# A convolution chain in three stages: half loads issued ahead of the last stage, its results evicted in groups, tables first, and one transfer per input strip

## The edit

Of each of the loads 0, 1 and 2 of the last stage the half of channels 0 to 127 is issued by ScalarE's queue during the last channels of the second stage, into parts of `graw` that are free by then; `graw` and `direct` get KH outermost, with the halves exchanged, and the slots another order. All five slots are filled before the first row set instead of three. Results are evicted three times per eight steps: positions 0 to 2 and 5 to 7 by ScalarE, 3 and 4 by VectorE, each group with neighbouring elements innermost. In the first stage ScalarE instead of VectorE rounds the tables, strip 1 of x is issued after the tables have landed, and a strip is one transfer of 64 rows of 16 KB to the lower or the upper 64 partitions instead of two transfers in rows of 512 bytes.

```diff
-        xs = n_.sbuf("xs", [128, 2, BLK_Y, HW])
+        xs = n_.sbuf("xs", [128, BLK_Y, W])
...
-                for f in range(HALVES):
-                    sp.dma_start(xs[64 * f:64 * f + D, u % 2],
-                                 x[:, u * BLK_Y:(u + 1) * BLK_Y, f * HW:(f + 1) * HW]).then_inc(x_loaded[u % 2], DMA)
+                first = u % 2 * 64
+                sp.dma_start(xs[first:first + D], x[:, u * BLK_Y:(u + 1) * BLK_Y, :]).then_inc(x_loaded[u % 2], DMA)
...
+            sp.wait_ge(loaded, 7 * DMA)
             load(1)
...
-            own, other = slice(64 * f, 64 * f + 64), slice(64 - 64 * f, 128 - 64 * f)
+            first = u % 2 * 64
+            own, other = slice(first, first + 64), slice(64 - first, 128 - first)
...
             for cut in range(CUTS):
                 split_hi(0, cut)
+            act.wait_ge(loaded, 7 * DMA)
+            for to, src, top in kinds:
+                act.copy(real(top), src).then_inc(high, 1)
+            act.copy(real(tap_tab[:]), tap_raw).then_inc(mixed, 1)
...
-            dve.wait_ge(loaded, 7 * DMA)
...
-            for to, src, top in kinds:
-                dve.tensor_copy(real(top), src).then_inc(high, 1)
+            for to in (filt_mov, wdw_mov):
+                dve.memset(to[:, C:], 0.0).then_inc(mixed, 1)
...
-            dve.tensor_copy(real(tap_tab[:]), tap_raw).then_inc(mixed, 1)
...
-    EARLY = BLK_X // LOAD + SLOTS - DIRECT // LOAD
+    EARLY = SLOTS
...
+    Y_GROUPS = ((0, HALO, 0), (HALO, 2, 1), (HALO + 2, BLK_X - HALO - 2, 0))
+    BY_ENGINE = [sum(1 for group in Y_GROUPS if group[2] == e) for e in range(2)]
+    FREE_EARLY, UP_TO_DIRECT, UP_TO_GRAW = 640, 256, 7264
...
+    TURN = (4, 1, 2, 3, 0)
+    AHEAD_AT = {C - 11: (0, C - 8, 0), C - 7: (1, C - 4, C), C - 5: (2, C - 4, C)}
...
-        graw = o.sbuf("graw", [128, SLOTS, KH, LOAD, TY - 1, TX])
+        graw = o.sbuf("graw", [128, KH, SLOTS, LOAD, TY - 1, TX])
...
-            return graw[:, i % SLOTS, :, l, :, c0:c0 + BX]
+            return graw[:, :, TURN[i % SLOTS], l, :, c0:c0 + BX]
...
+        def load_g(eng, i, f):
+            wait(eng, y_done, DIRECT + (i - SLOTS + 1) * LOAD if i >= SLOTS else 0)
+            ...
+                dst = graw[parity:128:2, KH - 1 - f, TURN[i % SLOTS]]
...
             for i in range(EARLY):
-                load_g(i)
+                for f in range(KH):
+                    if f or i >= len(AHEAD_AT):
+                        load_g(sp, i, f)
...
-                wait(pe, y_out[q % 2], (q - NB) // 2 + 1)
+                if q >= NB:
+                    r, xx = divmod(q, BLK_X)
+                    i = max(i for i, group in enumerate(Y_GROUPS) if group[0] <= xx)
+                    e = Y_GROUPS[i][2]
+                    pe.wait_ge(y_out[e], (r - 1) * BY_ENGINE[e] + sum(1 for group in Y_GROUPS[:i + 1] if group[2] == e))
...
+            for first, count, of in Y_GROUPS:
+                if of == e and xx == first + count - 1:
+                    eng.wait_ge(y_done, q + 1)
+                    wait(eng, y_stored[r % 2], DMA * (r // 2))
+                    at = (first - HALO) % BLK_X
+                    out = yb[r % 2 * D:(r % 2 + 1) * D].rearrange("p t (c x) -> p (t c) x", x=BLK_X)
+                    return y_ps[0:D, first:first + count, :].rearrange("p n a -> p a n"), out[:, :, at:at + count]
...
+                if c in AHEAD_AT:
+                    i, parts_h, parts_e = AHEAD_AT[c]
+                    for sem in g_stored:
+                        act.wait_ge(sem, G_DMAS * DMA * C // KH // 2 // G_PAIRS)
+                    act.wait_ge(h_lo, parts_h)
+                    wait(act, e_lo, parts_e)
+                    load_g(act, i, 0)
...
-                if q >= LAG and (q - LAG) % 2 == 0:
-                    src, dst = put_y(act, q - LAG)
+                group = put_y(act, q - LAG, 0) if q >= LAG else None
+                if group:
+                    src, dst = group
                     act.activation(dst, src, ACT.Identity, bias=bias[:, 0:1]).then_inc(y_out[0], 1)
```

More of the change, by code:

```diff
@@ L196, in conv_in_beside_composites @@
         cos_high, filt_high, wdw_high = spare[:, 0:COS], spare[:, COS:COS + C], spare[:, COS + C:COS + 2 * C]
+        kinds = ((cos_tab[:], cos_raw[:, 0:COS], cos_high), (filt_mov[:], filt_raw, filt_high),
+                 (wdw_mov[:], wdw_raw, wdw_high))
         h_view = h_dram.rearrange("g p y j b -> y p g (j b)")
@@ L319, in split_strip @@
             rows = slice(BLK_Y // 2 * top, BLK_Y // 2 * (top + 1))
-            eng.wait_ge(x_loaded[u % 2], (u // 2 + 1) * DMA * HALVES)
+            eng.wait_ge(x_loaded[u % 2], (u // 2 + 1) * DMA)
             wait(eng, mm_done, (u - 1) * SETS)
-            own, other = slice(64 * f, 64 * f + 64), slice(64 - 64 * f, 128 - 64 * f)
+            first = u % 2 * 64
+            own, other = slice(first, first + 64), slice(64 - first, 128 - first)
             blocks = xsplit[:, u % 2, f].rearrange("p b (r x) -> p r b x", x=BLK_X)
-            return (xs[own, u % 2, rows].rearrange("p r (b x) -> p r b x", x=BLK_X), blocks[own, rows],
+            return (xs[own, rows, f * HW:(f + 1) * HW].rearrange("p r (b x) -> p r b x", x=BLK_X), blocks[own, rows],
                     blocks[other, rows])
@@ L396, in on_vector @@
                 split_lo(0, cut)
-            dve.wait_ge(loaded, 7 * DMA)
-            cos_mov = cos_tab[:]
-            kinds = ((cos_mov, cos_raw[:, 0:COS], cos_high), (filt_mov[:], filt_raw, filt_high),
-                     (wdw_mov[:], wdw_raw, wdw_high))
-            for to, src, top in kinds:
-                dve.tensor_copy(real(top), src).then_inc(high, 1)
+            for to in (filt_mov, wdw_mov):
+                dve.memset(to[:, C:], 0.0).then_inc(mixed, 1)
             for k, (to, src, top) in enumerate(kinds):
@@ L408, in on_vector @@
                                          ).then_inc(mixed, 1)
-            dve.tensor_copy(real(tap_tab[:]), tap_raw).then_inc(mixed, 1)
-            for to in (filt_mov, wdw_mov):
-                dve.memset(to[:, C:], 0.0).then_inc(mixed, 1)
             for kind, a in steps:
@@ L489, in composites_applied_then_conv_out @@
     NB = 8
-    FREE_EARLY, UP_TO_DIRECT = 640, 7040
+    Y_GROUPS = ((0, HALO, 0), (HALO, 2, 1), (HALO + 2, BLK_X - HALO - 2, 0))
[3 more added lines that the diff above has]
+    AHEAD_AT = {C - 11: (0, C - 8, 0), C - 7: (1, C - 4, C), C - 5: (2, C - 4, C)}
     with ExitStack() as ctx:
@@ L507, in composites_applied_then_conv_out @@
         h_two = n.sbuf("h", [128, 2, BY, GRP, BX])
+        n.sbuf("up_to_direct", [128, UP_TO_DIRECT // 4])
         mem.close()
@@ L510, in composites_applied_then_conv_out @@
         ghi = o.sbuf("ghi", [128, HI_SLOTS, KH, TY - 1, BX])
-        graw = o.sbuf("graw", [128, SLOTS, KH, LOAD, TY - 1, TX])
-        o.sbuf("up_to_direct", [128, UP_TO_DIRECT // 4])
+        o.sbuf("up_to_graw", [128, UP_TO_GRAW // 4])
+        graw = o.sbuf("graw", [128, KH, SLOTS, LOAD, TY - 1, TX])
         direct = o.sbuf("direct", [128, KH, DIRECT, TY - 1, TX])
@@ L554, in load_h @@
                           h_dram[k].rearrange("p y j b -> p (y j b)")).then_inc(h_loaded[k % H_SLOTS], DMA)
+        def load_g(eng, i, f):
+            wait(eng, y_done, DIRECT + (i - SLOTS + 1) * LOAD if i >= SLOTS else 0)
+            px = (DIRECT + i * LOAD + FIRST_PX) % PX
+            for parity in range(2):
+                at = (px + parity * SHIFT) % PX
+                chans = g_dram[f * 128:(f + 1) * 128].rearrange("(i o) p t -> o i p t", o=2)[parity]
+                dst = graw[parity:128:2, KH - 1 - f, TURN[i % SLOTS]]
+                if i < LOADS - 1:
+                    eng.dma_start(dst.rearrange("p l t c -> p l (t c)"), chans[:, at:at + LOAD, :]
+                                  ).then_inc(gelu_loaded[i % SLOTS], DMA)
+                    continue
+                for l in range(LOAD):
+                    eng.dma_start(dst[:, l].rearrange("p t c -> p (t c)"), chans[:, at + l, :]
+                                  ).then_inc(last_loaded[l], DMA)
         def on_sync(sp):
@@ L561, in store_g @@
                     first = FIRST_DIRECT[parity]
-                    sp.dma_start(direct[c:c + 1, f].rearrange("o l t c -> o l (t c)"),
+                    sp.dma_start(direct[c:c + 1, KH - 1 - f].rearrange("o l t c -> o l (t c)"),
                                  g[first:first + DIRECT, p % G_PAIRS, parity, 0:BY].rearrange("l t c -> l (t c)")
@@ L568, in store_g @@
                                      ).then_inc(g_stored[p % G_PAIRS], DMA)
[L570 to L585, removed]
             def store_y(r):
-                for done in y_out:
-                    sp.wait_ge(done, (r + 1) * BLK_X // 2)
+                for done, count in zip(y_out, BY_ENGINE):
+                    sp.wait_ge(done, (r + 1) * count)
                 sp.dma_start(y.rearrange("d (t s) w -> d t s w", s=BLK_Y)[:, :, r, :], yb[r % 2 * D:(r % 2 + 1) * D]
@@ L679, in on_tensor, with put_y @@
```

(12 more changed lines are left out.)

## The program it belongs to

```python
x = conv1x1(x, w_in) + b_in                       # 64 -> 256 channels
xp = x.reshape(B, C, H // P, P, W // P, P).transpose(0, 1, 2, 4, 3, 5)
xf = jnp.fft.rfft2(xp) * fft_filter               # per 8 x 8 patch
x = jnp.fft.irfft2(xf, s=(P, P))  # back to (B, C, H, W)
x = depthwise_conv7x7(x, w_dw) + b_dw
x = gelu(x, approximate=False)
return conv1x1(x, w_out) + b_out                  # 256 -> 64 channels
```

## Where the time went without the edit

| what | value |
|---|---|
| measured, median of 3 runs | 1270.42 us (1269.94 to 1273.09) |
| the profiled execution's own time | 1263.81 us |
| its span on the slowest core | 1261.4 us |
| busy share: TensorE, VectorE, ScalarE | 90%, 74%, 59% |
| moved by DMA over the span | 320.27 MB, mean 254 GB/s |
| granted TensorE clock, mean of that core | 0.979 |
| L750, rounding one position on ScalarE, 128 x 1024 | 1056 ns each |
| L351 on ScalarE, 128 x 512, written in pairs | 621 to 622 ns each |
| six matmuls of one step of the last stage (L679) | 1.62 to 1.64 us in the chain |

### Profiler output for the unedited kernel

How to read it: one execution, slowest core, us unless ns; L and a number is a source line. 1 busy time by engine, 2 the same in 40 slices (tenths; PEclk the granted TensorE clock), 3 DMA queues, 4 the chain that set the end, 5 groups by cost and what they waited for, 6 DMA issues and landing times.

```text
span 1261.4 us, 31816 instructions; the slowest of 8 cores (1258.6 to 1261.4 us)
## 1 busy us (share of the span) xinstructions
PE 1138.0 (90%) x13072; PEld 1020.6 (81%) x13072; DVE 930.8 (74%) x1279; ACT 739.0 (59%) x1006; POOL 28.0 (2%) x77
## 2 busy tenths in 40 slices
PE   2999988989969999999999999999999788887776
PEld 2998988989869999999999999999999633333332
DVE  4767776776766777777677777777777499998886
ACT  2656665656654555555555455555545388887775
POOL 0000000000020000000000000000000000000000
PEclk8998998999989999999999999999999899999999
DMA  9599999999988778778778877788786599999994
GB/s 201 137 258 282 293 257 298 243 296 279 301 259 260 237 232 250 238 226 246 240 238 230 250 238 236 237 241 238 237 247 191 156 326 315 331 332 326 327 313 116
DMA packets 252182, 320.27 MB, mean 254 GB/s; under 512 B 17964, under 2 KB 198790, under 8 KB 244998
## 3 DMA queue, kind: packets, MB, share of 16 engines
q1 hardware_dynamic: 238230, 245.04, 66.1%
q10 hardware_dynamic: 13808, 73.20, 19.7%
HBM read 156.42 MB, written 153.09 MB: 245 GB/s over the span
## 4 chain that ended last, share of the span: by engine, by line
PE 67%; DVE 11%; DMA 10%; issue 6%; ACT 3%; SPq 2%; ACTq 0%; DVEq 0%
PE out_ps L633 49%; PE in_tp L303 5%; DMA y<-h_last 5%; PE out_ps L679 4%; PE in_psx L276 3%; DVE h_last L833 3%; PE in_psx L277 3%; DVE out_graw L830 2%; DMA hidden<-in_h_first 2%; PE in_tp L296 2%; DMA hidden<-h_last 2%; ACT out_ghi L750 2%; DVE in_xsplit L389 2%; PE in_tp L311 1%; DMA h_last<-wdw_t 1%
## 5 line engine op out<-in xcount | busy, mean ns | idle before, releaser
L633 PE MATMUL out_ps<-sp_hi,sp_ehi 64*128 64x272 f32 (+9 forms) x3072 | 465.7, 297 | 10.6 <-DVE sp_lo L820 10.6
L633 PE MATMUL out_ps<-sp_lo,sp_ehi 64*128 64x272 f32 (+9 forms) x3072 | 460.5, 293 | 0.0
L633 PE MATMUL out_ps<-sp_hi,sp_elo 64*128 64x272 f32 (+9 forms) x3072 | 459.4, 293 | 0.0
L733 ACT ACTIVATE sp_g<-out_ps,b_dw 128x561 f32<-128x561 f32 x256 | 186.5, 730 | 292.7 <-PE out_ps L633 289.6
L633 PEld LDWEIGHTS out_ps<-sp_hi,sp_ehi 64*128 64x128 f32 (+1 forms) x3072 | 298.1, 178 | 16.0 <-issue 10.7
L633 PEld LDWEIGHTS out_ps<-sp_hi,sp_elo 64*128 64x128 f32 (+1 forms) x3072 | 299.1, 178 | 0.0
L633 PEld LDWEIGHTS out_ps<-sp_lo,sp_ehi 64*128 64x128 f32 (+1 forms) x3072 | 298.9, 178 | 0.0
L679 PE MATMUL out_ps<-out_ghi,out_w_parts 128*64 128x512 f32 x512 | 166.4, 406 | 59.3 <-DVE out_graw L830 46.3
L787 DVE TENSOR_TENSOR sp_elo<-sp_eraw,sp_ehi 64x448 fp32r<-64x448 f32 (+1 forms) x256 | 144.1, 564 | 59.7 <-ACT sp_ehi L697 53.6
L679 PEld LDWEIGHTS out_ps<-out_ghi,out_w_parts 128*64 128x64 f32 x512 | 61.9, 136 | 137.8 <-DVE out_graw L830 89.5
L276 PE MATMUL in_psx<-in_w_hi,in_xsplit 128*128 128x256 f32 x512 | 140.8, 304 | 30.4 <-DVE in_xsplit L389 16.0
(11 more groups left out here) (58 smaller groups left out, 1200.3 us busy)
## 6 DMA issues: line engine op xcount, KB each, us to landing
out_graw<-gelu SPq DMA_DIRECT2D x108, 528.0 KB, 10.5
sp_h<-hidden ACTq DMA_DIRECT2D x41, 960.0 KB, 7.1
hidden<-in_h_first SPq DMA_DIRECT2D x64, 512.0 KB, 6.0
hidden<-h_last SPq DMA_DIRECT2D x56, 512.0 KB, 6.6
gelu<-sp_g SPq DMA_DIRECT2D x128, 214.5 KB
gelu<-sp_g SPq DMA_DIRECT2D x128, 181.5 KB
sp_h_third<-hidden ACTq DMA_DIRECT2D x21, 960.0 KB, 7.2
in_xs<-x SPq DMA_DIRECT2D x32, 512.0 KB, 8.2
```

The lines of the kernel that those rows point to most:

```text
L633: return pe.matmul(bank[0:rows * BLK_X, r0 + down - t0:r1 + down - t0, 0:cols], real(weights[:, at * BLK_X:(at + rows) * BLK_X]), real(v[p ...
L733: act.activation(g[:, c // 2 % G_PAIRS, c % 2], ps[:, c % BUFS, AT[c % 2]:AT[c % 2] + TY * TROW].rearrange("p (t c) -> p t c", c=TROW)[:, ...
```

## Timing with the edit

Faster: a run takes 0.79% less time than it did.

The changed kernel takes 1261.01 us (median of 4 runs) where the kernel before takes 1270.18: ratio 0.9921, 95% interval 0.9901 to 0.9941, 9 to 10 us less. The ratios, and the means over the cores of timed runs further on, leave out slow runs, in which the cores of one die show a lower granted clock, as in the one of these four that took 1298.7 us. The forecast was 1250 us: the direction and the range held, the size did not.

What follows compares the result with a forecast made beforehand. It took DMA, with TensorE nearly full, to bound the first stage, and DMA, VectorE close behind, the last. Gains of 4 + 2 + 10 + 4 = 20 us gave 1250 us, within 1235 to 1266.

Steps and rivals of the forecast that it cites:

- Tables first: Kernel start: strip 1 held back, tap copy and most rounding on ScalarE; TensorE starts about 2 us sooner; 4 us counted.
- Rows of 16 KB: First stage: larger rows lift x's 16.8 MB toward 331 GB/s, at most 8 us; 2 us counted, TensorE nearly full.
- Half loads ahead: Before the last stage: three half loads, 3.2 MB, move into a stretch with DMA engines at 0.40; 10 us.
- DMA alone left as the bound: Last stage: ScalarE about 12 us a row, VectorE 11, TensorE 13; fewer DMA gaps and a shorter tail give 4 us.
- The way to the slower side: Last stage: groups cost 3.9 us each, ScalarE 16.2 us a row, 22 us longer, near 1286 us; chance of slower 0.09.

## Afterwards

### Why the forecast had the direction and missed the size

The main cause of the gain is the first stage, by its two parts together (tables first, and one transfer of 16 KB rows per strip of x): the second stage begins at 374.8 us in the one profile of the kernel before and at 368.0 us in the mean of the eight profiled kernels that have both parts, 6.8 us earlier. With that part alone on the kernel before, the time was 1259.3 against 1268.3 us (ratio 0.9949, 0.9893 to 1.0005, which just includes 1); the mean over the cores fell by 8.9 us, and its highest run (1254.7) lies below the lowest of the kernel before (1261.5). The changed kernel has 0.9921, and it stays between 0.9921 and 0.9930 without the loads ahead, without the groups, or with a sixth slot. The last stage's part, of which 14 of the 20 us were forecast, gave next to nothing: 253.9 us from first to last matmul before, 252.9 after, and the end of the kernel behind the last matmul, forecast to be shorter, grew from 8.9 to 9.8 us (9.1 with single evictions).

- **Tables first, 4 us forecast.** The first unit does start 3.6 us earlier (27.0 to 23.4 us). As a gain of its own the step failed: with the tables alone the lead was 2.7 us at the first unit and 0.7 us at the start of the second stage, and the time did not move (0.9993). The first stage runs with the DMA engines full (share 1.04 at 100 to 150 us before); that a lead of the other engines is lost there was argued and not tested.
- **Rows of 16 KB, 2 us forecast, at most 8.** Mis-sized: with them alone the second stage begins 5.3 us earlier. They take some 32,000 packets out (252,182 to 220,181 over the span, the same 320.3 MB). I had held TensorE to be nearly as full as the DMA engines; its busy time there includes waits. The Trainium skill, "DMA: Bandwidth & Descriptors", section "Why small descriptors are slow (HBM only)", gives each packet about 3 cycles on top of one per 32 bytes. By that page a 512-byte row takes 19 cycles instead of 16, and 3/19 of the 58 us that 16.8 MB take at 287 GB/s would be an estimate of 9 us; the trace agrees in kind, with 5.3 us. That the two parts' 6 us came close to the 6.8 us measured is luck: one was too high and the other too low.
- **What stays open there.** Neither part alone moved the kernel's time (0.9993 both), though the mean over cores and timed runs fell by 2.4 us with the tables (1262.4 to 1260.0) and by 4.4 us with the rows (1261.7 to 1257.3), and by 8.9 us with both (1262.9 to 1254.0). The metric is the slowest core. In four of the ten runs in the mean of the rows alone, one core or two end 8.5 to 14.5 us behind the median core, at a granted clock of 0.951 to 0.973; in the sixteen runs of the kernel before beside them the slowest core is at most 7.0 us behind. Whether the rows bring such a core about or chance did was not found; one of four runs with both parts has one as well, 14.4 us behind.
- **Half loads ahead, 10 us forecast.** This step failed outright: it priced a head start of transfers for which nothing waited. The transfer did move, and the DMA engines were busy at 980 to 990 us (share 0.95). But in the last stage no engine waits for these loads, on any core, neither in the kernel before nor in the changed one; behind 4 us at its start, for the last results of the second stage, the only transfers waited for are the stores of its own results. With the three half loads issued late again the last stage took 252.5 us, no longer than with them (252.9). What the head start did change is where the DMA engines rest: five slots hold 10.8 MB, the first 16 steps take none of it, and when all slots were full at about 1020 us the DMA engines stood half idle for 20 us, 0.48 x 20 = 9.6 us, about the 9.8 us that 3.2 MB take at 331 GB/s.
- **DMA alone left as the bound, engines at 12 to 13 us a row, 4 us forecast.** The prices of the operations were right: groups of three at 1.82 us, VectorE 11.0 us a row. The step that failed was to add them up per engine, and to take full DMA engines for the bound. ScalarE works in order: at two steps' distance it waits for the group's last step before it rounds the next position, and a row takes 15.1 to 15.2 us, no less than the 14.8 us of VectorE's work in a row of the kernel before. With 23.8 MB less to load, the stage still took 242.0 us; with the evictions one step later as well, 193.5 us, about 12 us a row. With all its loads the changed kernel takes the same 15.1 to 15.2 us in its first six rows on every core, though from 1060 to 1100 us the DMA engines are full (share 0.99 to 1.03). What is left up to 252.9 us, 11 us, comes in the later rows, where ScalarE waits 13.1 us in the mean of the cores for the stores of row sets; with the loads cut it waits for none. So by the waits it is through these stores that the traffic costs time. A sixth slot, which filled the gap (281 instead of 146 GB/s), took these waits to 8.4 us and shortened the stage by only 2.1 us.
- **The way to the slower side**, groups at the price of singles (3.9 us), did not come: 1.82 us. ScalarE did set the pace, but by its order and not by that price. The sum there was off as well: 22 us longer and 4 us saved at the start make 1288 us, not 1286.

### What to carry to other kernels

A head start of transfers is worth time only where an engine waits for them: look for that wait before counting microseconds, and then for the room of the buffers. Full DMA engines are no proof that a stage goes at their pace. The sum of an engine's durations is its pace only if nothing in its order waits for another engine; where an eviction waits for a step just issued, try it a step further back before its price is lowered. Where a stage with full DMA engines reads in small rows, larger rows can shorten it, and a faster start need not; and test the parts of a change together as well as alone.

### What the runs showed of the hardware

- An eviction on ScalarE that writes single elements at steps of 32 bytes costs 1294 ns for 512; in groups of three it costs 1818 ns for 1536, although it reads three results of TensorE at once. On VectorE 512 singles cost 1247 ns and 1024 elements in pairs 1290 ns.
- One more step of distance between rounding and eviction, with no other edit, took the last stage with cut loads from 242.0 to 193.5 us.
- The DMA engines were full (share 1.01, 323 GB/s at 1100 to 1150 us of the changed kernel) while rows took 15.1 to 15.2 us; with 23.8 MB less to load (share 0.73) rows in the same stretch took just as long.
- Reading 16.8 MB in rows of 16 KB instead of 512 bytes let the first stage end 5.3 us earlier, at 369.5 instead of 374.8 us.
